# One mixer change in a fused routed-FFN / mixer / routed-FFN kernel: h and B/C squares on ScalarE, one root for two norm scales, and the arc tangent in another place

**Profiler page.** How to read it: one execution, slowest core, us unless ns; L and a number is a source line. 1 busy time by engine, 2 the same in 40 slices (tenths; PEclk the granted TensorE clock), 3 DMA queues, 4 the chain that set the end, 5 groups by cost and what they waited for, 6 DMA issues and landing times.

```text
span 760.3 us, 13660 instructions
## 1 busy us (share of the span) xinstructions
PE 640.7 (84%) x3768; PEld 473.1 (62%) x3768; DVE 552.7 (73%) x1706; ACT 373.2 (49%) x705; POOL 520.6 (68%) x656
## 2 busy tenths in 40 slices
PE   3378969999943678989999999899988989999991
PEld 2245548889841245656666757476855558898960
DVE  4666756666629989897989899989874656666638
ACT  1122214545423889686776766654213215454535
POOL 3787784666654886897879669786785735666650
PEclk9999989999985779999999999998999999999996
DMA  9511222333215000000000000000000133233228
GB/s 264 175 44 53 81 69 73 92 86 91 74 46 201 0 1 1 0 2 1 1 1 1 2 8 12 18 8 22 23 32 30 55 96 83 84 90 91 73 68 285
DMA packets 49368, 46.34 MB, mean 61 GB/s; under 512 B 8456, under 2 KB 42861, under 8 KB 49296
## 3 DMA queue, kind: packets, MB, share of 16 engines
q1 hardware_dynamic: 40592, 28.54, 13.1%
q0 software_dynamic: 8704, 16.93, 6.9%
HBM read 25.30 MB, written 21.19 MB: 61 GB/s over the span
## 4 chain that ended last, share of the span: by engine, by line
PE 40%; POOL 28%; issue 14%; DVE 10%; ACT 5%; DMA 2%; SPq 0%; POOLq 0%; DVEq 0%; ACTq 0%
POOL xs L717 12%; POOL ys L733 8%; PE ps_tr L1709 4%; PE ps_tr L2111 3%; PE ps_go L1709 2%; PE ps_go L2098 2%; PE ps_go L1880 2%; PE ps_go L1884 2%; PE ps_tr L1897 2%; POOL arena L551 1%; PE ps_go L2111 1%; PE ps_b L1931 1%; PE ps_go L1930 1%; PE ps_a L2085 1%; PE ps_a L2087 1%
## 5 line engine op out<-in xcount | busy, mean ns | idle before, releaser
L733 POOL DMA_INDIRECT ys<-arena,dest x144 | 140.8, 978 | 89.0 <-issue 64.7
L717 POOL DMA_INDIRECT xs<-rows,pos x128 | 127.3, 995 | 53.0 <-issue 35.8
L2111 PE MATMUL ps_tr<-w_down_e,arena 128*128 x384 | 50.7, 275 | 0.0
L1556 DVE TENSOR_TENSOR hid<-silu_a,ps_b 128x512 f32<-128x512 f32 x36 | 24.8, 688 | 35.2 <-ACT silu_a L1048 35.2
L1556 DVE TENSOR_TENSOR hid<-silu_a,ps_a 128x512 f32<-128x512 f32 x36 | 24.7, 687 | 34.1 <-ACT silu_a L1048 34.1
L1028 ACT ACTIVATE silu_a<-ps_a 128x512 f32<-128x512 f32 x32 | 19.1, 597 | 56.3 <-PE ps_a L2049 55.2
L2111 PEld LDWEIGHTS ps_tr<-w_down_e,arena 128*128 128x128 f32 x384 | 46.7, 192 | 0.0
L1523 DVE TENSOR_TENSOR hid<-silu_a,ps_b 128x512 f32<-128x512 f32 x32 | 21.9, 686 | 32.1 <-PE ps_b L2051 30.2
L1057 ACT ACTIVATE arena<-ps_go 128x512 f32<-128x512 f32 x72 | 42.6, 592 | 2.0 <-PE ps_go L2098 2.0
L2098 PE MATMUL ps_go<-ident,hid 128*128 128x128 f32 x288 | 43.2, 272 | 0.2
L2098 PEld LDWEIGHTS ps_go<-ident,hid 128*128 128x128 f32 x288 | 35.6, 140 | 10.0 <-DVE hid L1556 0.5
(11 more groups left out here) (362 smaller groups left out, 1982.4 us busy)
## 6 DMA issues: line engine op xcount, KB each, us to landing
arena<-xs SPq DMA_DIRECT2D x144, 65.0 KB, 1.9
rows<-ys SPq DMA_DIRECT2D x8, 512.0 KB, 3.6
arena<-ys SPq DMA_DIRECT2D x8, 512.0 KB, 6.7
ys<-arena,dest POOLq DMA_INDIRECT x144
x<-in_L_attn_x SPq DMA_DIRECT2D x8, 256.0 KB, 4.7
arena<-in_L_ffn_ew SPq DMA_DIRECT2D x4, 512.0 KB, 7.0
xs<-rows,pos POOLq DMA_INDIRECT x128, 2.3
out<-x SPq DMA_DIRECT2D x8, 256.0 KB, 2.8
```

The lines of the kernel that those rows point to most:

```text
L717: pool.indirect_dma_start(xs, bass.IndirectOffsetOnAxis(pos[:, n, i:i + 1], 0), rows[:, n * TT + i % TT, :], None).then_inc(scattered, 16)
L733: pool.indirect_dma_start(ys, bass.IndirectOffsetOnAxis(dest[:, i:i + 1], 0), y_out[:, p % YRING, j, :], None, bounds_check=2 * TOK - 1, o ...
L1556: dve.tensor_tensor(hid[:, p % 2, 0, :].rearrange("p (j h) -> p j h", j=2), silu_a[:, p % 2, :].rearrange("p (j h) -> p j h", j=2), ps_pai ...
L2111: r = pe.matmul(ps_answers(p)[:, j * P:(j + 1) * P], hid_t[:, p % 2, at:at + P], w_down_e[:, bass.ds(which[2 * p + j], 1), k, :].rearrange ...
```

**Timings so far.**

| what | value |
|---|---|
| median of 3 runs (760.17 to 763.1) | 762.84 us |
| the profiled execution: time, span | 762.02 us, 760.3 us |
| PE busy | 640.7 us (84%) |
| DVE busy | 552.7 us (73%) |
| POOL busy | 520.6 us (68%) |
| ACT busy | 373.2 us (49%) |
| PE / DVE / ACT / POOL busy in 340 to 390 us (inside the mixer) | 48.41 / 43.57 / 33.15 / 38.18 us |
| chain that ended last: PE / POOL / issue / DVE / ACT | 40% / 28% / 14% / 10% / 5% |

**Computes.**

```python
x = x + 0.5 * ffn(layernorm(x))      # 4096 tokens x 128, 8 experts, top 2
x = x + attn(layernorm(x))           # the stage that the change touches
x = x + 0.5 * ffn(layernorm(x))
...
def _rmsnorm(x, w):
    v = jnp.mean(x * x, axis=-1, keepdims=True)
    return x * jax.lax.rsqrt(v + EPS) * w
...
# in the mixer: D_INNER 256, 4 heads, D_STATE 16, causal convolution of 4 taps
xBC = jax.nn.silu(y)
u, Bm, Cm = jnp.split(xBC, [D_INNER, D_INNER + D_STATE], axis=-1)
Bm = Bm / (jnp.linalg.norm(Bm, axis=-1, keepdims=True) + EPS)
Cm = Cm / (jnp.linalg.norm(Cm, axis=-1, keepdims=True) + EPS)
dt = jax.nn.softplus(dt_raw + dt_bias)
def step(carry, inp):                # scanned over the tokens of a sequence
    w, ys = carry
    dt_t, B_t, C_t, u_t = inp
    S = 1.0 / (1.0 + dt_t[:, :, None] ** 2 * A[None])
    Sb = S[:, :, None, :]
    dtb = dt_t[:, :, None, None]
    w = Sb * (w - dtb * Ab * ys + dtb * Bu)
    ys = ys + dtb * w
    o = jnp.einsum('bhdn,bn->bhd', ys, C_t)
    return ((w, ys), o)
...
h = x + _mixer(_rmsnorm(x, norm1_w), ...)
hn = _rmsnorm(h, norm2_w)
ffn = jax.nn.silu(hn @ gate_w.T) * (hn @ up_w.T) @ down_w.T
return h + ffn
```

**Change tried.** Squares of h: VectorE's mean and variance of h are replaced by four squarings with a sum on ScalarE (`h_squares`), and GpSimd makes mean square plus epsilon and the power. B/C: ScalarE copies and squares the transposed B/C (`bc_take`), VectorE only sums. The two scales of the first norm come from one power over 8 values, by rstd * rsqrt(var * rstd^2 + RMS_EPS) = (var * (1 + RMS_EPS) + LN_EPS * RMS_EPS)^-0.5. Several small copies on VectorE are dropped, and the offset of the C phase is put into the phase's start. In the lists, the arc tangent stands before the load of the SiLU and sine table, behind `h_start`; GpSimd's angle product stands right behind the four-tap sum; VectorE's sum of h (`mixed`) stands before two `ffn_hidden` stages. Declarations of tiles and semaphores are left out here.

```diff
@@ -532,16 +529,13 @@
 
                 after(pool, zn_ready, n - 3)
                 after(pool, hb_ready, n - 3)
-                step(pool.tensor_scalar(asmall[:, 0, :], var, LN_EPS, None, ALU.add))
-                step(pool.tensor_tensor(arstd[:, m, :], asmall[:, 0, :], minus_half[:, 0, :], ALU.pow))
-                step(pool.tensor_tensor(asmall[:, 1, :], arstd[:, m, :], arstd[:, m, :], ALU.mult))
-                step(pool.tensor_tensor(asmall[:, 2, :], asmall[:, 1, :], var, ALU.mult))
-                step(pool.tensor_scalar(asmall[:, 3, :], asmall[:, 2, :], RMS_EPS, None, ALU.add))
-                step(pool.tensor_tensor(asmall[:, 0, :], asmall[:, 3, :], minus_half[:, 0, :], ALU.pow))
-                step(pool.tensor_tensor(azr[:, m, :], arstd[:, m, :], asmall[:, 0, :], ALU.mult))
-                step(pool.tensor_scalar(asmall[:, 1, :], amv[:, m, :, 0], -1.0, None, ALU.mult))
-                pool.tensor_tensor(offset[:, m, 0, :], asmall[:, 1, :], azr[:, m, :], ALU.mult)
-                pool.tensor_tensor(offset[:, m, 1, :], asmall[:, 1, :], arstd[:, m, :], ALU.mult).then_inc(arstd_ready, 1)
+                after(pool, arstd_ready, n)
+                pool.tensor_scalar(asmall[:, 0, :], var, 1.0 + RMS_EPS, LN_EPS * RMS_EPS, ALU.mult, ALU.add)
+                pool.tensor_scalar(asmall[:, 1, :], var, LN_EPS, None, ALU.add)
+                step(pool.tensor_scalar(asmall[:, 2, :], amv[:, m, :, 0], -1.0, None, ALU.mult))
+                step(pool.tensor_tensor(ascale[:, m, :, :], asmall[:, 0:2, :], minus_half[:, 0:2, :], ALU.pow))
+                pool.tensor_tensor(offset[:, m, :, :], asmall[:, 2:3, :].broadcast_to([P, 2, TT]), ascale[:, m, :, :],
+                                   ALU.mult).then_inc(arstd_ready, 1)
 
             def bc_conv(b, q):
                 n = SQ * b + q
...
@@ -557,7 +551,8 @@
             def bc_norms(b, q):
                 n = SQ * b + q
                 pool.wait_ge(bc_n2_ready, n + 1)
-                pool.tensor_tensor(bc_n[:, 1, :], bc_n[:, 0, :], half8[:, :], ALU.pow).then_inc(bc_norm_ready, 1)
+                step(pool.tensor_tensor(bc_n[:, 1, :], bc_n[:, 0, :], half8[:, :], ALU.pow))
+                pool.tensor_scalar(bc_n[:, 2, :], bc_n[:, 1, :], RMS_EPS, None, ALU.add).then_inc(bc_norm_ready, 1)
 
             def bc_spread(b, q):
 
...
@@ -576,9 +571,8 @@
 
                 after(pool, state_ready, TT * (n - 1))
                 after(pool, bf_ready, n - 1)
-                refs_own.step(pool.tensor_tensor(refs[:, :, :], cinc[:, :, :], ctot[:, :, :], ALU.subtract))
-                refs_own.settle()
-                refs_own.step(pool.tensor_tensor(refs[:, :, :], refs[:, :, :], cmid[:, :, :], ALU.add))
+                refs_own.step(pool.tensor_scalar(refs[:, :, 0:1], cmid[:, :, 0:1], 1.0, 0.0, ALU.mult, ALU.add))
+                refs_own.step(pool.tensor_tensor(refs[:, :, 1:], cinc[:, :, 0:CT - 1], cmid[:, :, 1:], ALU.add))
                 refs_own.settle()
                 d = decay[:, q, :, :]
                 for j in range(CT):
...
@@ -613,8 +607,9 @@
 
             def tail(b, q):
 
-                pool.wait_ge(hmv_ready, SQ * b + q + 1)
-                pool.tensor_tensor(hsm[:, 2, :], hsm[:, 1, :], minus_half[:, 0, :], ALU.pow).then_inc(hr_ready, 1)
+                pool.wait_ge(hsq_ready, SQ * b + q + 1)
+                step(pool.tensor_scalar(hsm[:, 0, :], hsq[:, :], 1.0 / P, RMS_EPS, ALU.mult, ALU.add))
+                pool.tensor_tensor(hsm[:, 1, :], hsm[:, 0, :], minus_half[:, 0, :], ALU.pow).then_inc(hr_ready, 1)
 
             def h_norm(b, q):
                 n = SQ * b + q
...
@@ -654,12 +649,12 @@
 
             def body(at):
                 do(bc_conv, at(-3))
+                do(angle_in, at(-3))
                 do(gated_output, at(-5), 1)
                 do(norms, at(-1))
                 do(route_scatter, early(at(-9)), 0)
                 do(route_rstd, at(-7))
                 do(route_scatter, early(at(-9)), 1)
-                do(angle_in, at(-3))
                 do(log_refs, at(-3))
                 do(bc_norms, at(-3))
                 do(c_relative, at(-4))
...
@@ -848,6 +843,15 @@
                 after(act, bct_ps_ready, n)
                 act.activation(bc_silu[:, :], bc_act, ACT.Silu, bias=col[:, C_CONVBC:C_CONVBC + 1]).then_inc(silu_bc_done, 1)
 
+            def bc_take(b, q):
+                n = SQ * b + q
+                act.wait_ge(bct_ps_ready, n + 1)
+
+                after(act, bcn_ready, n)
+                tokens = pb["bct"][:, 0:2 * TT * DS].rearrange("p (g n) -> p g n", n=DS)
+                act.activation(bc_tm[:, :, :], tokens, ACT.Copy)
+                act.activation(bc_sq[:, :, :], tokens, ACT.Square).then_inc(bc_sq_ready, 1)
+
             def dt_parts(b, q):
 
                 n = SQ * b + q
...
@@ -929,6 +933,17 @@
                 act.wait_ge(hnt_ps_ready, n + 1)
                 after(act, up_ps_ready, FC * n)
                 act.activation(hnt, pb["hnt"], ACT.Copy, scale=col[:, C_NORM2:C_NORM2 + 1]).then_inc(hnt_ready, 1)
+
+            def h_squares(b, q):
+
+                n = SQ * b + q
+                act.wait_ge(mix_read, n + 1)
+
+                after(act, hnt_ps_ready, n)
+                after(act, hr_ready, n)
+                for t in range(TT):
+                    r = act.activation(hn[:, t, :], hb[:, t, :], ACT.Square, accum_out=hsq[:, t:t + 1])
+                r.then_inc(hsq_ready, 1)
 
             def silu_gate(b, q, c):
                 n = SQ * b + q
...
@@ -969,13 +984,15 @@
                 do(root, at(-5))
                 do(inverse_ln, at(-5))
                 do(inverse_exp, at(-5))
+                do(h_start, at(-7))
+                do(arctan, at(-5))
                 silu_sin_set(at)
                 do(sine_c, at(-6))
-                do(h_start, at(-7))
                 do(sine_b, at(-6))
                 do(silu_gate, at(-8), 0)
                 do(silu_gate, at(-8), 1)
                 do(c_places, at(-6))
+                do(h_squares, at(-7))
                 do(silu_gate, at(-8), 2)
                 do(silu_u, at(-5), 1)
                 do(silu_u, at(-5), 0)
...
@@ -983,8 +1000,8 @@
                 do(silu_bc, at(-5))
                 do(tm_copy, at(-6), 0)
                 do(silu_z, at(-5), 1)
+                do(bc_take, at(-5))
                 do(tm_copy, at(-6), 1)
-                do(arctan, at(-5))
                 exp_ln_set(at)
                 do(zt_copy, at(-4))
                 do(decays, at(-5))
...
@@ -1174,9 +1191,7 @@
 
             def bc_squares(b, q):
                 n = SQ * b + q
-                dve.wait_ge(bct_ps_ready, n + 1)
-                step(dve.tensor_copy(bc_tm[:, :, :], pb["bct"][:, 0:2 * TT * DS].rearrange("p (g n) -> p g n", n=DS)))
-                step(dve.tensor_tensor(bc_sq[:, :, :], bc_tm[:, :, :], bc_tm[:, :, :], ALU.mult))
+                dve.wait_ge(bc_sq_ready, n + 1)
                 dve.reduce_sum(bc_n[:, 0, :], bc_sq[:, :, :], axis=mybir.AxisListType.X).then_inc(bc_n2_ready, 1)
 
             def bc_normed(b, q):
...
@@ -1185,7 +1200,6 @@
                 dve.wait_ge(bc_norm_ready, n + 1)
 
                 after(dve, bc_rep_ready, n)
-                step(dve.tensor_scalar(bc_n[:, 2, :], bc_n[:, 1, :], RMS_EPS, None, ALU.add))
                 step(dve.reciprocal(bc_n[:, 0, :], bc_n[:, 2, :]))
                 dve.tensor_tensor(bc_nn[:, :, :], bc_tm[:, :, :], bc_n[:, 0, :].rearrange("p (g a) -> p g a", a=1).broadcast_to([P, 2 * TT, DS]),
                                   ALU.mult).then_inc(bcn_ready, 1)
...
@@ -1199,10 +1213,10 @@
                 step(dve.tensor_tensor_scan(t5, restart[:, :, :].rearrange("p c n -> p (c n)"), t3[q], 0.0,
                                             ALU.mult, ALU.add))
                 after(dve, decay_args_ready, n)
-                dve.tensor_copy(flat(ctot), chunks(t5)[:, :, CH - 1])
                 step(dve.tensor_copy(flat(cmid), chunks(t5)[:, :, CH // 2 - 1]))
-                dve.tensor_tensor_scan(flat(cinc), flat(restart_small), flat(ctot), 0.0, ALU.mult,
+                dve.tensor_tensor_scan(flat(cinc), flat(restart_small), chunks(t5)[:, :, CH - 1], 0.0, ALU.mult,
                                        ALU.add).then_inc(chunk_logs_ready, 1)
+                dve.wait_ge(chunk_logs_ready, n + 1)
                 step(dve.tensor_tensor(chunks(t5), chunks(t5), spread(flat(cmid)), ALU.subtract))
                 dve.tensor_tensor(t0[q], t5, t3[q], ALU.subtract).then_inc(logs_ready, 1)
 
...
@@ -1212,17 +1226,16 @@
                 dve.wait_ge(turns_ready, n + 1)
                 step(dve.tensor_tensor_scan(t3[q], restart[:, :, :].rearrange("p c n -> p (c n)"), t2[q], 0.0,
                                             ALU.mult, ALU.add))
-                step(dve.tensor_copy(turns[:, 0, :], chunks(t3[q])[:, :, CH - 1]))
-                step(dve.tensor_scalar(turns[:, 1, :], turns[:, 0, :], ROUND, -ROUND, ALU.add, ALU.add))
```

(62 more changed lines are left out.)

**Outcome.** Run time went up by 1.6%.

The changed kernel takes 773.41 us (median of 8 runs, 772.25 to 775.1), the kernel before 761.57 us (8 runs, 760.11 to 763.1): 1.0157 times as long, 95% interval 1.0143 to 1.0172, or 11.8 us more. The profiled execution, one beside these eight, took 771.88 us, its span 770.2 us.

A forecast was written before the change was run, and what follows sets the result against it. The prediction took the later sine of C, delaying TensorE's B/C transpose, as the limit: about 1.2 us per block or none, 0 to 10 us over eight blocks, less 1 or 2 us in fill and drain; 767 us, range 755 to 777.

The forecast's parts named there:

- the sine would come late and VectorE's savings be spent waiting: Mixer's steady block: sine of C ready at about 414.7 or 413.4 us, against 408.8 before; VectorE waits there.
- this loses about 1.2 us per block, or none if the load overlaps, less 1 or 2 us in the fill and drain: TensorE's B/C transpose about 2.3 us later, less 1.16 us old wait; 0 to 10 us over eight blocks before fill/drain savings.
- the case priced at nothing: Before the sine of C, the first table load overlaps the wait: sine at 413.4 us, no loss per block.
- ScalarE's squares of h would hold up the last gate and the SiLUs of the next block: On ScalarE, squares wait for a sum of h some 4 us later, in front of that gate and those SiLUs.
- TensorE's 1.16 us wait in front of the dt projection would go: The ScalarE copy before this wait could come some 2 us earlier; the faster side has the wait disappear.
- The faster side: GpSimd, some 2 us lighter, reaches the product early; 1.2 us times eight saved, 753 us; faster by over 0.5%: 0.30.
- The cost of a switch of tables: On ScalarE before the sine of C: 1.28 us each for the arc tangent and sine table loads.

**Why the prediction was wrong, and what the time is made of.**

The main cause: the change put arc tangent and angle product in front of the sine of C, for which VectorE and behind it TensorE wait, and in GpSimd's list the product stood behind the four-tap sum of B/C, 6.6 us long (373.76 to 380.37 us). With nothing changed but the product set ahead of the sum, the changed kernel took 765.68 us, 3.4 us over the kernel before on that chip, instead of 11.8 us: 8.4 of the 11.8 us. The share is that of the swap in the full change. It is not a share that adds to others, since the moves without the lighter work cost 18.4 us and the work without the moves 8.9 us. Nor is it the early arc tangent as such that costs: with the arc tangent early and the product ahead of the sum the loss is 0.2 to 0.6%, with arc tangent, start of h and product all back at their old places it is 0.8 to 1.5% (770.79 us).

- **That the sine would come late and VectorE's savings be spent waiting: right.** Forecast was a sine ready at 413.4 or 414.7 us where VectorE wanted it at 409.44, a wait of 4 to 5 us. Measured were 5.43 us in a steady block and 31.2 us in seven. The load of the arc tangent's table did overlap the wait for the product (loaded at 378.49, arc tangent at 381.62 us).
- **That this loses about 1.2 us per block, or none if the load overlaps, less 1 or 2 us in the fill and drain (the first and last blocks): this step failed.** It gave 0 to 10 us, and 767 us as the forecast, 4.2 us over the 762.84 us known then; measured were 11.8 us. The load did overlap, the case priced at nothing, and the five blocks behind the fill still lost 6.5 us together, 1.3 us each on average. And the fill lost time instead of giving some back: the dt projection, the matmuls on TensorE that make dt, went from 3.6 us early (259.62 against 263.26) to 3.0 us late (292.97 against 289.95). In that block ScalarE waited 4.97 us for the product and TensorE 4.10 us for the features of C; with the product ahead of the sum these waits were 0.41 and 1.01 us, and the next dt projection started at 289.52 us. The lead of 3.6 us was worth nothing in itself: the kernel before with only the one root and the dropped copies also started early, at 258.93 us, and was at 289.49 us one block later.
- **Two ties left out of the sum.** The forecast let a late sine reach TensorE by way of the sum of h and the next B/C transpose. But TensorE's second half of the u projection waits for the C features itself (6.8 us in four blocks), and that comes earlier. And GpSimd's list came into the loop, with whatever stands in it. In one steady block GpSimd's work is the chain that ended last from 359.81 us to the arc tangent at 381.62 us, the four-tap sum only its last part; in a later step four indirect DMA issues of the routing (482.30 to 489.43 us) stood ahead of the sum, and the sines of two blocks lay 41.7 us apart (458.81 and 500.48), against 37.8 before (444.40 and 482.21), where four such issues stood ahead of the sum too, but not of the sine. What each entry of the list adds was not measured. From the chain of the changed kernel that ended last:

```profile
359.81 1.67 POOL bc_n L554
...
373.78 4.13 POOL arena L545 x4
...
380.32 1.28 POOL arena L638
381.62 0.64 ACT arena L910
```

- **That ScalarE's squares of h would hold up the last gate and the SiLUs of the next block: alone, they cost only in the drain.** The kernel before with nothing but the h part (squares on ScalarE, VectorE's sum of h earlier, its statistics gone) took 766.85 us, 4.9 us over; its steady blocks kept the pace of before, and in the drain TensorE waited 2.79 us for the gate. The changed kernel has the same wait (3.07 us at 541.74 us), and so has the one with the product ahead of the sum (2.79 us). In the profiled execution of the latter, 3.2 us longer in span than before, 1.3 us had arisen by the last dt projection and 1.9 us behind it, where this wait lies. That the wait makes these 1.9 us is likely, not shown; the full change had lost 9.5 of its 9.9 us by the last dt projection in spite of it.
- **That TensorE's 1.16 us wait in front of the dt projection would go: right**, and worth nothing, since the waits for the C features took its place.
- **The faster side**, a GpSimd some 2 us lighter that reaches the product in time: it did not happen. GpSimd's saving (the norm chain of the first norm) is followed in its list by steps that wait for VectorE, and went into a longer wait there: in front of the first of these steps GpSimd idled 22.9 us in six blocks, 15.4 us in the kernel before. Timeline of GpSimd after, the end of the norm chain and this step ("issue" stands where the profile names no releaser; VectorE's update of the state, for which the step also waits, ended at 357.40 us):

```profile
348.80 0.20 POOL L537 TENSOR_TENSOR offset<-asmall,ascale 128x8 f32<-128x8 f32 x1
357.55 0.20 POOL L574 TENSOR_SCALAR refs<-cmid 128x4 f32<-128x4 f32 x1 [8.54 <-issue]
```

- **The cost of a switch of tables** was taken as the load alone, 1.28 us. Here a pass starts 1.94 us after the one before it with a load between (382.29 to 384.23), and 0.53 us without (384.23 to 384.76): a switch costs 1.41 us, 0.13 us more than was taken, too little to explain the miss. The Trainium skill, page "ScalarE: Activation LUTs", section "What ACT_TABLE_LOAD costs", puts load and drain at about 2.66 us; its 1283 ns for the load agree with this trace, its total does not, and the measurement decides.

What stays open: putting the order back did not bring the time back. With arc tangent and start of h at their old places the changed kernel took 770.36 us, with the product too 770.79 us, 8.9 us over. Its pieces alone, each on the kernel before, cost 4.9 us (h part), 2.1 us (copy and square of B/C on ScalarE) and nothing (root and copies, 761.27 against 761.92 us), some 6.4 us together; the intervals, 2.9 to 5.5 us, 0.3 to 4.2 us and 6.4 to 11.6 us for the whole, are too wide to say whether 2.5 us are missing or none. Where the time arises differs, though: the h part alone was 0.5 us behind at the last dt projection, the whole 8.3 us (475.14 against 466.86). In the traces TensorE's granted clock fell in stretches where the kernel before had 1.00. In each of the three kernels that had the B/C passes on ScalarE and the arc tangent at its old place, TensorE waited 1.93 or 1.94 us in front of three dt projections, with such a stretch behind the second and third of these waits, where the kernel before has waits of 1.59 us and none. But the B/C passes are not all of it: with them back on VectorE too the changed kernel, with its waits of 1.59 us, still had a clock of 0.69 in 330 to 340 us and took 768.99 us, and the kernel with root and copies alone had 0.67 there and lost nothing in the end. What made the clock fall, and how much of the time it cost, no run here isolates.

**What to carry to other kernels.**

Before a stage is moved ahead in one engine's list, follow what it needs to the lists of the other engines: a small step that was in nobody's way (a product of 1.27 us) becomes part of the chain, and inherits all that stands before it in its own list: 8.4 us here. Size such a delay in the fill and in the drain separately from the steady part (one block of the fill, with a wait of 4.10 us on TensorE, turned a lead of 3.6 into a lag of 3.0 us). Taking work off an engine brings nothing where its list waits for others anyway (761.27 against 761.92 us with the root and the copies alone). And work handed to another engine costs by where it stands in the list: with the squares of h on ScalarE alone the kernel took 4.9 us more, though the last dt projection of the mixer started only 0.5 us later.

**What the runs showed of the hardware that was not expected.**

A sum taken along with ScalarE's square is an instruction of its own: each square of h (0.29 us) is followed by a read of the accumulator of 0.19 us, which overlaps it and the next square in part; the next square starts 0.31 us after this one (353.83 us). Timeline of ScalarE after:

```profile
353.52 0.31 ACT L945 ACTIVATE silu_a<-arena 128x128 f32<-128x128 f32 x1 [1.15 <-DVE arena L1348]
353.74 0.19 ACT L945 ACTIVATION_READ_ACCUMULATOR silu_a<-arena 128x1 f32 x1
```

The table load is issued before the wait of the pass that needs it (378.49 us, with the pass at 381.62), so part of a wait hides it. And a TensorE that is busy in nearly all of a block can still be granted about half its clock for some microseconds: 0.57 in 359 to 371 us in the kernel with the B/C passes alone, behind a wait of 1.94 us, where the kernel before has 1.00 in the same stretch; that block cost 4.9 us more.
